# VectorE's order of work in an attention pass over edges: the accumulator's addition moved ahead of the weighting and the lane maxima

### What does this kernel compute?

```python
att = jnp.einsum('mhd,mhd->mh', Q[receivers], K[senders]) / np.sqrt(DK).astype(np.float32)
att = jnp.exp(att + 3.0 - att.max())
ssum = jax.ops.segment_sum(att, receivers, num_segments=N)
denom = ssum[receivers]
att = jnp.where(denom == 0, 0.0, att / jnp.where(denom == 0, 1.0, denom))
msg = att[..., None] * V[senders]
agg = jax.ops.segment_sum(msg, receivers, num_segments=N)
```

### What was edited?

VectorE's `slot` function gets another order. The addition of step `u - 5` now stands directly behind the scores of step `u`, then comes the weighting of V of step `u - 4`, and, in every fourth step, the lane maxima last. Operations, operands and semaphores are the same, and the other engines' orders too.

```diff
                 if live(i, u):
                     reduce(i, u)
-                    if u % MAC == MAC - 1:
-                        lane_top(i, u - MAC + 1)
-                if live(i, u - 4):
-                    weigh(i, u - 4)
                 if live(i, u - 5):
                     if isinstance(i, int) and i + u == 5:
                         dve.wait_ge(cleared, 3)
                     add(i, u - 5)
+                if live(i, u - 4):
+                    weigh(i, u - 4)
+                if live(i, u) and u % MAC == MAC - 1:
+                    lane_top(i, u - MAC + 1)
```

### What does the profiler show before the change?

How to read it: one execution, slowest core, us unless ns; L and a number is a source line. 1 busy time by engine, 2 the same in 40 slices (tenths; PEclk the granted TensorE clock), 3 DMA queues, 4 the chain that set the end, 5 groups by cost and what they waited for, 6 DMA issues and landing times. The chain is left out here.

```text
span 4351.3 us, 62063 instructions
## 1 busy us (share of the span) xinstructions
PE 3542.7 (81%) x16587; PEld 2646.8 (61%) x16588; DVE 2615.9 (60%) x5770; ACT 1373.7 (32%) x4268; POOL 546.8 (13%) x542
## 2 busy tenths in 40 slices
PE   0278887676899999999658279989998997799999
PEld 0145554333555555555444158978896887698988
DVE  9777776887899999999795533333333221422321
ACT  0010000554778788788314111111111000321211
POOL 0000000000544444444230000000000000000000
PEclk9999998998999999999889689999998999899999
DMA  3020000133777777777110265575566454310100
GB/s 133 20 91 25 28 26 28 81 155 135 251 246 248 249 246 248 249 247 247 62 37 1 108 208 168 163 260 179 163 207 227 146 155 119 92 37 28 35 31 19
DMA packets 252915, 586.98 MB, mean 135 GB/s; under 512 B 24763, under 2 KB 120334, under 8 KB 251243
## 3 DMA queue, kind: packets, MB, share of 16 engines
q1 hardware_dynamic: 185963, 339.53, 23.8%
q0 software_dynamic: 66816, 245.68, 17.3%
HBM read 471.28 MB, written 113.69 MB: 134 GB/s over the span
## 5 line engine op out<-in xcount | busy, mean ns | idle before, releaser
L1959 PE MATMUL psA<-adj,x_hi 125*128 125x500 f32 (+1 forms) x2100 | 777.5, 370 | 132.9 <-DMA adj<-adj_d 132.3
L1959 PE MATMUL psA<-adj,x_lo 125*128 125x500 f32 (+1 forms) x2100 | 774.3, 369 | 0.0
L961 POOL DMA_INDIRECT t_kv<-kv_d,t_index x464 | 469.4, 1012 | 853.1 <-PE t_psA L1074 435.2
L1074 PE MATMUL t_psA<-t_kv,t_oh 128*125 128x261 f32 x1856 | 461.5, 391 | 63.9 <-DVE acc L1153 50.6
L1959 PEld LDWEIGHTS psA<-adj,x_hi 125*128 125x128 f32 x2100 | 400.2, 191 | 184.4 <-DMA adj<-adj_d 135.5
L1074 PEld LDWEIGHTS t_psA<-t_kv,t_oh 128*125 128x125 f32 x1856 | 331.7, 187 | 240.9 <-issue 94.0
L1002 ACT ACTIVATE t_kv<-t_kv 128x64 f32<-128x64 f32 x1856 | 466.7, 333 | 5.8 <-issue 5.8
L1057 PE MATMUL t_psQ<-q,t_ohT 125*128 x928 | 447.3, 604 | 0.1
L1959 PEld LDWEIGHTS psA<-adj,x_lo 125*128 125x128 f32 x2100 | 400.6, 191 | 46.3
L2053 DVE TENSOR_TENSOR z_lo<-psA,z_hi 128x500 fp32r<-128x500 f32 (+1 forms) x84 | 46.4, 615 | 605.1 <-ACT z_hi L2007 605.1
L1100 DVE TENSOR_TENSOR t_kv<-t_psQ,t_kv 128x1024 f32<-128x1024 f32 x232 | 288.5, 1244 | 44.1 <-PE t_psQ L1057 43.3
(11 more groups left out here) (431 smaller groups left out, 6741.9 us busy)
## 6 DMA issues: line engine op xcount, KB each, us to landing
adj<-adj_d SPq DMA_DIRECT2D x300, 250.0 KB, 2.7
adj<-adj_d SPq DMA_DIRECT2D x225, 188.0 KB, 2.4
adj_d<-slab SPq DMA_DIRECT2D x4, 6250.0 KB, 17.2
adj_d<-slab SPq DMA_DIRECT2D x3, 4700.0 KB, 15.8
member<-key_d SPq DMA_DIRECT2D x8, 1664.0 KB, 19.6
hi_d<-st_hi SPq DMA_DIRECT2D x50, 256.0 KB
lo_d<-st_lo SPq DMA_DIRECT2D x50, 256.0 KB
x_hi<-hi_d SPq DMA_DIRECT2D x10, 1280.0 KB, 9.1
```

Source lines behind the costliest of these rows:

```text
L961: nc.gpsimd.indirect_dma_start(kv[:, 2 * (u % U) + h, :], None, kv_d, bass.IndirectOffsetOnAxis(ap=index[:, u // MAC % 2, col:col + 1], ax ...
L1074: t = nc.tensor.matmul(psA[0:T, a, 0:AH], oh[:, u % U, h, :], kv[:, 2 * (u % U) + h, D + a * AH:D + (a + 1) * AH], start=(h == 0), stop=(h ...
L1959: t = nc.tensor.matmul(psA[:, f, 0:w], xs[k][0:T, s, f * P:(f + 1) * P], ring[0:T, n % AR, 0:w], start=(s == 0 and k == 0), stop=(s == NT ...
```

### How fast was the old version?

| | before |
|---|---|
| time, median of 3 runs | 4359.1 us (4358.8 to 4362.69) |
| profiled execution, own time | 4353.0 us |
| profiled execution, span | 4351.3 us |
| granted TensorE clock, 1200 to 1900 us | 1.00 of full speed |
| 1400 to 1600 us: TensorE matmuls busy | 187.52 us of 200 |
| 1400 to 1600 us: VectorE busy | 186.62 us of 200 |
| 1400 to 1600 us: ScalarE busy | 159.58 us of 200 |
| multiplications by K, L1100 | x232, mean 1244 ns |

### Faster or slower?

Run time stayed within half a per cent, down by 0.25%.

The changed kernel takes 4346.57 us (median of 8 runs, 4342.8 to 4352.97) against 4358.95 us before (8 runs): ratio 0.9975, 95% interval 0.9964 to 0.9985, so 12.4 us faster. The predicted 4370 us and its range from 4358 us were too high.

The account below looks back on a forecast made before the run. VectorE and TensorE were taken to bound each other in the pass over the edges. The spreading's cost, less saved waiting, plus the weighting's 0.05 us gave 0.2 us a group, 58 groups, about 11 us more: 4370 us, range 4358 to 4383.

Parts of the forecast that it names:

- a loop between VectorE and TensorE: Pass over the edges: VectorE's last operation releases TensorE's sums, Q's expansion follows, and multiplication by K waits 0.20 and 0.45 us.
- the spreading's cost behind the fourth step: Fourth step, TensorE: the spreading's 0.49 us moves onto the path; sums begin at about 1419.6 instead of 1419.45.
- its way to the other side: Sums follow the spreading more closely, maxima finish sooner; saved waiting wins 0.1 to 0.2 us a group, 4350 us; faster 0.11.
- the 0.16 us that its row calls idle: VectorE, fourth step: the maxima no longer directly follow the scores, which removes 0.16 us of waiting.
- the release "at nearly the same moment": Three steps of four: weighting instead of addition releases the sums, nearly no shift; weighting last adds perhaps 0.05 us elsewhere.

### Why was the prediction wrong?

The prediction forecast 11 us more, and the kernel became 12.4 us faster (ratio 0.9975, interval 0.9964 to 0.9985).

In what follows a group is four steps, and its fourth step is the one with the lane maxima. "The sums" are TensorE's sums by receiver; "the spreading" is its spreading of the maxima, which in its order stands ahead of the sums behind the fourth step.

**What held.** The pass over the edges is bounded by a loop between VectorE and TensorE: the end of VectorE's step releases the sums, the expansion of Q comes behind the sums, and the multiplication by K behind the expansion. After the change the multiplications still wait for the expansion (0.21 us ahead of the fourth). The number of operations is the same, and the spreading did come onto the path: TensorE is idle for 0.65 us ahead of it.

**The step that failed first: the spreading's cost behind the fourth step.** The prediction put the sums 0.45 us behind the spreading's start and the maxima's end 4.6 us behind the fourth multiplication, and so the sums 5.1 us behind it, 0.15 us more than the 4.94 us of the group that it read. Measured are 4.77 us. Three terms were mis-sized: the maxima began 3.60 us behind the multiplication instead of 3.74, lasted 0.79 us instead of 0.86, and the sums began 0.32 us behind the spreading's start. The prediction had named this as its way to the other side, with a chance of 0.11 for a faster kernel.

The first of the three has two parts. Removing the maxima's wait for the scores saves more than the 0.16 us that its row calls idle: from the scores' start to the maxima's it was 1.38 us before, and 1.13 us now pass from the scores to the addition. And before, the addition followed the weighting's start by 0.73 us in the fourth step but by 0.60 us elsewhere. The addition's read of its tile number, standing open behind the short maxima and the weighting, would explain these 0.13 us; behind the long score operation it is covered. With the maxima alone moved last, the addition followed by 0.60 us in the fourth step too; that the read is what stood open there is argued and not measured.

**A term that was left out: weights loaded behind the spreading.** The weights of the sums are now loaded while the spreading runs, 0.11 us ahead of the first matmul instead of at most 0.03 us. The sums then take 1.93 us instead of 2.00 or 2.03, and the next multiplication comes 3.90 us behind their start instead of 3.99. With the maxima alone moved last the same 3.90 us showed, and the kernel was 7.1 us faster by the medians (ratio 0.9984, 0.9975 to 0.9993). In the changed kernel with the forms of the two waits exchanged, the early load is lost in every other group, and there alone the 3.90 us become 4.00 us. So the step that was to make the change slower makes it faster.

**The other step that failed: the release "at nearly the same moment".** The prediction gave the weighting as a step's last operation a cost of 0.05 us. It brings 0.06 us in each group instead. TensorE's sums have two waits. The one that stands alone ahead of them lets their first matmul start 0.15 us behind VectorE's end, the one that their first weight load carries 0.05 us; of these 0.10 us, 0.03 us is lost again, as the sums take 2.03 instead of 2.00 us. Before, the addition ended last, and its wait stood alone in seven steps of eight; after, at the second step of each group, the weighting ends last, and its wait is the carried one. One added instruction between the two waits, which exchanges their forms, shortened the pass of the kernel before by 5.2 us and lengthened that of the changed kernel by 5.6 us, with VectorE's order untouched in both. The Trainium skill bears on this in "Perfetto Trace Analysis", section "Identifying Dependency Chains": an instruction with several waits may have wait instructions inserted ahead of it. Its section "Tensor Engine Instruction (MATMUL, LD_WEIGHTS)" adds that such an instruction is decoded and pushed into a wait queue before its semaphores are satisfied. By that rule the carried wait should be the quicker hand-over, and the trace agrees: 0.05 against 0.15 us.

**The main cause of the measured outcome.** The loop has four stretches in each group. From the fourth multiplication to the sums behind it, it became shorter by 0.10 us, from those sums to the second multiplication by 0.09 us, and from there to the sums behind the second by 0.09 us; the last stretch grew by 0.03 us. Four steps take 16.87 instead of 17.12 us, 14.5 us in 58 groups, against 13.3 us by which the pass became shorter. The larger part comes from the maxima's place: 7.4 us of the pass with that move alone. Of the rest, the second step's hand-over through the carried wait is worth 0.06 us a group, 3.5 us in 58 groups. The two exchanges of waits measured more than that, since the first also sped up every other release behind the fourth step and the second also lost the early weight load in every other group.

**Why both moves belong together.** With addition and weighting exchanged but the maxima left directly behind the scores, the kernel was 40 us slower (4396.56 us, ratio 1.009). The read of the tile number, about 0.30 us, and 0.19 us of register work then follow three short operations that wait on each other, and VectorE is idle for 0.57 us in every fourth step. When the read alone was moved ahead, the gap at that place went and one of 0.59 us opened behind the next short operations (4370.0 us). In the changed kernel the read stands behind the 1.22 us score operation and shows no gap.

**Open.** The last operation of the maxima takes 0.28 us in the changed kernel and 0.34 us with the maxima alone moved, some 0.06 us in a group or 3 us in all. Why was not tried.

### To carry to other kernels

When the order of one engine is changed, read what releases the other engine afterwards down to the form of the wait: in this kernel a consumer with two waits did best where its first instruction carried the one that ends last. Ask also what the sequencer does between the operations: a register read ahead of an operation cost nothing behind a long instruction and stood open behind short ones that wait on each other. An operation that comes onto the path costs what separates its start from the next operation's, less what it lets that operation prepare, not its own duration.

### What did the hardware show unexpectedly?

- Two waits of the same sums are not alike: 0.05 to 0.06 us from VectorE's end to the first matmul where the sums' first weight load carries the wait that ends last, 0.14 to 0.15 us where that wait stands alone. About 0.06 us of it is kept, 3.5 us in this kernel for one such point in a 17.1 us loop.
- The first weight load of the sums behind the fourth step stood 0.11 us ahead of their first matmul in the changed kernel, 0.00 or 0.03 us in the kernel before. In both, with the maxima alone moved and in both exchanges of waits, the second multiplication came 4.00 or 4.01 us behind that weight load, whichever of these leads it had. So the start of the weight load, rather than that of the matmul, is the point to measure from.
- A read of one number from SBUF into VectorE's registers took 0.30 us (x232), and it hides or shows by its neighbours: no gap behind a 1.22 us operation, 0.57 us with its register work behind the short ones.
- Loop turns put 0.31 us of idle time labelled issue ahead of every eighth multiplication in the changed kernel, 8.4 us over the pass, and cost nothing: the multiplication of the step behind it comes 3.90 us behind the sums with and without it.
